# Where VectorE splits the last batch's squared activations: all of them behind the slots, none within the choice of experts

## Chip, cores and metric
One core of one Trainium2 chip runs the kernel. The metric is the time of one execution on the device in microseconds; the number for the kernel before is the median of three runs.

## The reference, cut to what matters
The input is 4 batches of 512 tokens with 512 channels. A bidirectional recurrence over the tokens gives `hidden_states`, on which this layer works:

```python
def _L0_ffn_ref(hidden_states, gate_w, bias_corr, up_w, down_w, shared_up_w, shared_down_w):
    E, G, TKG, K, D, H, HS, SCALE, CAP = 32, 8, 4, 4, 512, 256, 1024, 2.5, 256
    flat = hidden_states.reshape(T, D)
    scores = jax.nn.sigmoid(flat @ gate_w.T)
    topk_idx, topk_w = route_tokens(scores, bias_corr)   # 4 of 8 groups, then 4 of 32 experts
    e_flat = topk_idx.reshape(-1)
    pos = ...                                            # running number of the choice within its expert
    valid = pos < CAP
    xe = jnp.zeros((E, CAP, D)).at[e_flat, pos].set(flat[tok], mode='drop')
    h = relu2(jnp.einsum('ecd,ehd->ech', xe, up_w))      # relu2(x) = max(x, 0) ** 2
    ye = jnp.einsum('ech,edh->ecd', h, down_w)
    routed = ...                                         # gathered back, weighted and summed
    shared = relu2(hidden_states @ shared_up_w.T) @ shared_down_w.T
    return routed + shared
```

The kernel returns x plus this layer's result.

## The kernel before
All matrix products are made of three products of rounded parts: an operand is split into a high part (ScalarE, a copy to fp32r) and a low part (VectorE, the difference), and `three` multiplies high by high, high by low and low by high.

**First stage.** For each of 16 tiles (4 batches of 4 channel tiles) VectorE and ScalarE compute the recurrence; TensorE makes the gate's logits of a batch, turns its rows, and runs the shared layer: `up(b, j)` (L420) makes block j of eight (128 of the 1024 hidden channels by 512 tokens) into one of two ring buffers in PSUM, and `down` adds it up for four token tiles. For every block ScalarE runs `post(J)` (L630), J = 8 b + j: a ReLU out of the ring buffer (L641, it frees that buffer for `up` two uses later), a square into one of two buffers (L644), and the high part (L647 for the last batch, L655 for the others). VectorE's `h_low(J)` (L913) subtracts the high part from the square: this is the split of this document. Ahead of its square, `post(J)` waits for the split J - 2 (`wait(act, s_hl, J - 1)`, L643), since the square's buffer is then free.

**Routing of a batch.** VectorE's `choose(b)` (L966) computes scores, groups, the four experts of each token and a mask; TensorE's `positions(b)` (L455) counts from the mask with small matmuls; VectorE's `slots(b)` (L1029) makes of this the index `slot_of_choice`; GpSimd's `send(b)` (L1152) scatters the token rows to `slot_rows` in DRAM, sixteen indirect DMAs for each batch (L1170).

**The last batch, B - 1 = 3**, blocks 24 to 31. TensorE's order: `turn_rows`, the last `down` of batch 2, `up` of blocks 0 to 3, `positions`, `counts`, `up` of blocks 4 to 7, `last_down` (L445) for the token tiles 2 and 3 over all eight blocks, and the transposes of expert 0 (`turn_expert`, L472). ScalarE's: `post(24)`, `post(25)`, `sum_out` (L657, four copies out of PSUM), `post(26)` to `post(31)`, with one high part of expert 0's weights after `post(29)`. Here the high parts of all eight blocks are kept until `last_down`.

**Expert stage.** SyncE loads the first four experts' rows when all scatters have landed (L336). Then the loop over 32 experts runs with transposes, `expert_up`, `expert_down` on TensorE; high parts, ReLU, square and scaled results on ScalarE; low parts on VectorE; and GpSimd adds the results into DRAM by indirect DMA (L1198). The two remaining `last_down` come after the loop.

Each engine works through its own instructions in the order of the program; semaphores order the engines among each other.

Of the kernel before, what the change touches and what calls it, by code (L numbers as in the profile page):

```python
# [15 lines left out]
B, T, C = 4, 512, 512  # L16
# [10 lines left out]
NJ = HS // P  # L27
# [13 lines left out]
def adaln_moe_kernel(nc, xT, kT, xrow, cond, wdec, ubon, gateT, bias, upT, downT, supT, sdownT, out):  # L41
# [4 lines left out]
    with ctx:  # L46
# [203 lines left out]
        def last_h(x, j):  # L250

            return sup[x][:, :, j * P:(j + 1) * P]
# [560 lines left out]
        def _(dve):  # L813
            chain = [0]

            def link(ins):

                chain[0] += 1
                ins.then_inc(s_vec, 1)
                return chain[0]  # L820
# [4 lines left out]
            def after(n):  # L825
                dve.wait_ge(s_vec, n)
# [86 lines left out]
            def h_low(J):  # L913
                dve.wait_ge(s_hh, J + 1)
                if J // NJ == B - 1:
                    dve.tensor_tensor(last_h(1, J % NJ), hq[:, J % 2, :].rearrange("p (i t) -> p i t", i=NI),
                                      last_h(0, J % NJ).bitcast(FP), ALU.subtract).then_inc(s_hl, 1)
                    return
                dve.tensor_tensor(hl[:, J % 3, :], hq[:, J % 2, :], hh[:, J % 3, :].bitcast(FP),  # L919
                                  ALU.subtract).then_inc(s_hl, 1)  # L920
# [45 lines left out]
            def choose(b):  # L966
# [27 lines left out]
                for i in range(NI):  # L994
# [4 lines left out]
                after(link(dve.tensor_reduce(gmask[:, :, :], geq[:, :, :, :].rearrange("p i k g -> p i g k"), AX.X, ALU.add)))  # L999
                after(tt(ex[:, :, :].rearrange("p i (g x) -> p (i g) x", x=EG), scb[:, :, :].rearrange("p i (g x) -> p (i g) x", x=EG),  # L1000
                         gmask[:, :, :].rearrange("p i g -> p (i g)")[:, :, None].to_broadcast([P, NI * G, EG]), ALU.mult))
                if b == B - 1:
                    h_low(NJ * (B - 1))
                for i in range(NI):
                    last = link(dve.max(top[:, i, :], ex[:, i, :]))
                after(last)
                for i in range(NI):
                    last = link(dve.max_index(tix[:, i, :], top[:, i, :], ex[:, i, :]))
                after(last)
                if b == B - 1:  # L1010
                    h_low(NJ * (B - 1) + 1)
                after(link(dve.tensor_copy(tix16[:, :, :], tix[:, :, 0:K])))
                after(tt(eeq[:, :, :, :], tix16[:, :, :][:, :, :, None].to_broadcast([P, NI, K, E]),
                         expert16[:, :][:, None, None, :].to_broadcast([P, NI, K, E]), ALU.is_equal))
# [14 lines left out]
            def slots(b):  # L1029

                dve.wait_ge(s_pos, b + 1)
                pos = misc[:, P:P + NI * E].rearrange("p (i e) -> p i e", i=NI)
                after(link(dve.tensor_scalar(over[:, :, :], pos, float(CAP), float(2 * E * CAP), ALU.is_ge, ALU.mult)))
                dve.tensor_tensor(over[:, :, :], over[:, :, :], pos, ALU.add).then_inc(s_pint, 1)
                dve.wait_ge(s_pint, b + 1)
                after(tt(chosen[:, :, :, :], eeq[:, :, :, :], over[:, :, None, :].to_broadcast([P, NI, K, E]), ALU.mult))
                after(link(dve.tensor_reduce(chosum[:, :, :], chosen[:, :, :, :], AX.X, ALU.add)))
                dve.scalar_tensor_tensor(out=place_of[:, b, :].rearrange("p (i k) -> p i k", i=NI), in0=tix16[:, :, :],
                                         scalar=float(CAP), in1=chosum[:, :, :], op0=ALU.mult, op1=ALU.add).then_inc(s_place, 1)

            def spare_slots():

                dve.wait_ge(s_count, 1)
                link(dve.tensor_copy(ident_r[:, :], ident[:, :]))
                after(tt(spare[:, :].rearrange("p (e h) -> p e h", h=NS), slot[:, None, :].to_broadcast([P, E, NS]),
                         total[:, 0:E][:, :, None].to_broadcast([P, E, NS]), ALU.is_ge))
                dve.tensor_scalar(sparebits[:, :], spare[:, :], float(2 ** 30), None, ALU.mult).then_inc(s_spare, 1)

            for n in range(NT):
                s, c = divmod(n, NC)  # L1050
                wkv(n)
                if n == 0:
                    gate_parts()
                for q in SPLIT_AT.get(n, ()):
                    shared_weights_low(q)
                if s >= 1 and c == 0:
                    flat_low(n - 1)
                if s >= 1 and c == 1:
                    choose(s - 1)
                if s >= 1 and c == 3:  # L1060
                    slots(s - 1)
            wkv(NT)
            flat_low(NT - 1)
            choose(B - 1)
            h_low(NJ * (B - 1) + 2)
            slots(B - 1)
            h_low(NJ * (B - 1) + 3)
            spare_slots()
            for j in range(4, NJ):
                h_low(NJ * (B - 1) + j)  # L1070
# [179 lines left out]
```

## Time and profile before

| what | value |
|---|---|
| median of 3 runs | 557.49 us (556.32 to 557.68) |
| the profiled execution | 556.21 us, of which the span 554.5 us |
| TensorE busy | 427.8 us (77%) |
| VectorE busy | 396.1 us (71%) |
| ScalarE busy | 345.6 us (62%) |
| GpSimd busy | 213.6 us (39%) |
| mean granted clock of TensorE | 0.926 |

Times in the rows below are microseconds from the start of the span. The stretch around the change lies between 255 and 300 us; the loop over the experts fills 300 to some 500 us. Blocks follow one another on TensorE with overlap, so a row's duration is longer than the distance to the next row.

### The profile page before, as it was taken

How to read it: one execution, taken by the hardware profiler on the slowest of the kernel's cores; microseconds unless marked ns; L12 is line 12 of the kernel's file. 1: busy time of each engine (PE TensorE's matmuls, PEld its weight loads, DVE VectorE, ACT ScalarE, POOL GpSimd, SP SyncE). 2: the span in 40 equal slices, each digit the busy share in tenths (PEclk: the TensorE clock that was granted, in tenths of full speed). 3: DMA queues.
4: the chain of work that ended last, by engine and by line, in shares of the span. 5: the costliest groups of instructions: out<-in, count | busy, mean ns of one | idle time of the engine just before them, and what ended most of it. 6: DMA issues, size and time to landing. Idle time of an engine off the chain costs nothing. (4 is left out here: it accounts for less than half of the span.)

```text
span 554.5 us, 7867 instructions
## 1 busy us (share of the span) xinstructions
PE 427.8 (77%) x2365; PEld 356.3 (64%) x2365; DVE 396.1 (71%) x742; ACT 345.6 (62%) x524; POOL 213.6 (39%) x161
## 2 busy tenths in 40 slices
PE   0034692787879796989987999999999999996600
PEld 0023572564667575867865999999999999995500
DVE  5999789998899969995622776777767777772000
ACT  5655573764667574653732788888888888882000
POOL 1000000038500872037572256565565655543330
PEclk9997796987989899999988999999999999998955
DMA  7899873567821225008505897879997768775596
GB/s 246 332 337 387 336 277 154 216 249 234 258 57 43 75 72 76 2 4 313 97 16 212 277 303 273 254 273 265 276 309 257 267 240 260 211 238 118 73 176 127
DMA packets 46411, 113.58 MB, mean 205 GB/s; under 512 B 13653, under 2 KB 13781, under 8 KB 46320
## 3 DMA queue, kind: packets, MB, share of 16 engines
q1 hardware_dynamic: 22256, 73.15, 37.9%
q0 software_dynamic: 18192, 17.48, 18.0%
q10 hardware_dynamic: 5936, 22.63, 10.3%
q8 instruction: 12, 0.20, 0.1%
q14 instruction: 15, 0.12, 0.1%
HBM read 73.22 MB, written 69.21 MB: 257 GB/s over the span
## 5 line engine op out<-in xcount | busy, mean ns | idle before, releaser
L1170 POOL DMA_INDIRECT slot_rows<-token_rows,slot_of_choice x64 | 76.4, 1194 | 86.0 <-issue 53.5
L1198 POOL DMA_INDIRECT out_rows<-y,slot_token x36 | 64.7, 1798 | 57.8 <-ACT y L743 34.4
L1198 POOL DMA_INDIRECT half_sum<-y,slot_token x28 | 51.7, 1847 | 52.2 <-ACT y L743 47.9
L1074 DVE TENSOR_TENSOR parts<-work,parts 128x1024 fp32r<-128x1024 f32 x32 | 39.2, 1225 | 44.6 <-ACT parts L704 44.4
L743 ACT ACTIVATE y<-bank,slot_weight 128x512 f32<-128x512 f32 x64 | 44.0, 689 | 29.4 <-PE bank L362 22.8
L360 PE MATMUL bank<-shared_down,h_hi 128*128 128x512 f32 x96 | 42.6, 444 | 21.2 <-DVE h_lo L919 19.5
L360 PE MATMUL bank<-parts,shared_up 128*128 128x512 f32 x128 | 52.9, 413 | 3.6 <-ACT token_rows L685 2.2
L361 PE MATMUL bank<-parts,shared_up 128*128 128x512 f32 x128 | 51.6, 403 | 0.0
L362 PE MATMUL bank<-parts,shared_up 128*128 128x512 f32 x128 | 51.3, 401 | 0.0
L360 PE MATMUL bank<-parts,h_hi 128*128 128x512 f32 x128 | 50.3, 393 | 0.0
L361 PE MATMUL bank<-parts,h_hi 128*128 128x512 f32 x128 | 50.2, 392 | 0.0
L362 PE MATMUL bank<-parts,h_lo 128*128 128x512 f32 x128 | 49.9, 390 | 0.0
L1161 POOL IOTA token_rows<- 128x64 int32 x4 | 4.8, 1211 | 108.4 <-DMA slot_rows<-zeros 108.4
L360 PE MATMUL bank<-parts,gate_hi 128*32 128x512 f32 x16 | 8.1, 508 | 48.1 <-DVE parts L910 48.1
L362 PE MATMUL bank<-shared_down,h_lo 128*128 128x512 f32 x96 | 40.3, 420 | 0.0
L361 PE MATMUL bank<-shared_down,h_hi 128*128 128x512 f32 x96 | 40.2, 419 | 0.0
L1079 DVE TENSOR_TENSOR parts<-work,parts 128x1024 fp32r<-128x1024 f32 x32 | 39.0, 1218 | 1.5 <-ACT parts L709 1.5
L360 PEld LDWEIGHTS bank<-shared_down,h_hi 128*128 128x128 f32 x96 | 19.7, 205 | 30.3 <-DVE h_lo L919 24.0
L874 DVE TENSOR_TENSOR_SCAN work<-decay,work 128x512 f32<-128x512 f32 x32 | 39.0, 1219 | 0.0
L871 DVE TENSOR_TENSOR_SCAN work<-decay,work 128x512 f32<-128x512 f32 x32 | 38.9, 1217 | 0.0
L360 PE MATMUL bank<-xt,parts 128*128 128x256 f32 x128 | 37.7, 294 | 0.0
L360 PE MATMUL bank<-xt_odd,parts 128*128 128x256 f32 x128 | 37.2, 291 | 0.0
(167 smaller groups left out, 1265.1 us busy)
## 6 DMA issues: line engine op xcount, KB each, us to landing
slot_rows<-zeros ACTq DMA_DIRECT2D x7, 2560.0 KB, 12.9
slot_rows_in<-slot_rows SPq DMA_DIRECT2D x32, 560.0 KB, 5.8
work<-upT SPq DMA_DIRECT2D x32, 512.0 KB
work<-downT SPq DMA_DIRECT2D x32, 512.0 KB
work<-kT SPq DMA_DIRECT2D x16, 256.0 KB, 4.6
work<-xT SPq DMA_DIRECT2D x16, 256.0 KB, 3.7
half_sum<-zeros ACTq DMA_DIRECT2D x2, 2048.0 KB, 7.9
work<-half_sum SPq DMA_DIRECT2D x4, 1024.0 KB, 6.2
```

What stands on the lines that cost most here:

```text
L360: pe.matmul(dst, lhs[0], rhs[0], start=first, stop=False)
L361: pe.matmul(dst, lhs[0], rhs[1], start=False, stop=False)
L362: return pe.matmul(dst, lhs[1], rhs[0], start=False, stop=last)
L743: act.activation(yb[:, 2 * (u % 2) + h, :], ybank[h][:, :], ACT.Copy, scale=wx[:, u, h:h + 1]).then_inc(s_y, 1)
L871: return dve.tensor_tensor_scan(dst, decay(n), src, 0.0, ALU.mult, ALU.add)
L874: return link(dve.tensor_tensor_scan(x[:, ::-1], decay(n), x[:, ::-1], 0.0, ALU.mult, ALU.add))
L1074: dve.tensor_tensor(parts[u % 2][:, 1, 0:UPW], raw[:, u, 0:UPW], parts[u % 2][:, 0, 0:UPW].bitcast(FP), ALU.subtract).then_inc(s_upl, 1)
L1079: dve.tensor_tensor(parts[u % 2][:, 1, UPW:UPW + DNW], raw[:, u, UPW:UPW + DNW], parts[u % 2][:, 0, UPW:UPW + DNW].bitcast(FP), ALU.subtra ...
L1161: pl.iota(rowt[:, x, :, C + E:ROW].bitcast(I32), pattern=[[P, NI], [0, ROW - C - E]], base=b * T, channel_multiplier=1).then_inc(s_numbere ...
L1170: pl.indirect_dma_start(rows[:, :], bass.IndirectOffsetOnAxis(ap=place_of[:, b, i * K + k:i * K + k + 1], axis=0), rowt[:, x, i, :], None, ...
L1198: pl.indirect_dma_start(dst[:, :], bass.IndirectOffsetOnAxis(ap=token[:, e % RAW, h:h + 1], axis=0), yb[:, 2 * x + h, :], None, compute_op ...
```

## The change
VectorE's splits of the blocks 24 to 27 move. Before, split 24 stands in `choose` of the last batch ahead of the expert maxima, split 25 behind their indices, split 26 between `choose` and `slots`, and split 27 behind `slots`. After, all four stand in a row behind `slots` and ahead of `spare_slots`. Nothing is added or removed, and no other engine's program changes.

```diff
@@ -999,16 +999,12 @@
                 after(link(dve.tensor_reduce(gmask[:, :, :], geq[:, :, :, :].rearrange("p i k g -> p i g k"), AX.X, ALU.add)))
                 after(tt(ex[:, :, :].rearrange("p i (g x) -> p (i g) x", x=EG), scb[:, :, :].rearrange("p i (g x) -> p (i g) x", x=EG),
                          gmask[:, :, :].rearrange("p i g -> p (i g)")[:, :, None].to_broadcast([P, NI * G, EG]), ALU.mult))
-                if b == B - 1:
-                    h_low(NJ * (B - 1))
                 for i in range(NI):
                     last = link(dve.max(top[:, i, :], ex[:, i, :]))
                 after(last)
                 for i in range(NI):
                     last = link(dve.max_index(tix[:, i, :], top[:, i, :], ex[:, i, :]))
                 after(last)
-                if b == B - 1:
-                    h_low(NJ * (B - 1) + 1)
                 after(link(dve.tensor_copy(tix16[:, :, :], tix[:, :, 0:K])))
                 after(tt(eeq[:, :, :, :], tix16[:, :, :][:, :, :, None].to_broadcast([P, NI, K, E]),
                          expert16[:, :][:, None, None, :].to_broadcast([P, NI, K, E]), ALU.is_equal))
@@ -1062,9 +1058,9 @@
             wkv(NT)
             flat_low(NT - 1)
             choose(B - 1)
-            h_low(NJ * (B - 1) + 2)
             slots(B - 1)
-            h_low(NJ * (B - 1) + 3)
+            for j in range(4):
+                h_low(NJ * (B - 1) + j)
             spare_slots()
             for j in range(4, NJ):
                 h_low(NJ * (B - 1) + j)
```

## Rows read from the trace of the kernel before

**Rows 1.** Windows, TensorE alone: stretch and length, busy (instructions), granted clock, DMA share, GB/s.

```profile
107.00:110.00 3.00, 3.00 (x15) 1.00 1.02 419
121.00:124.00 3.00, 3.00 (x9) 0.50 1.01 384
284.00:288.00 4.00, 3.85 (x10) 0.57 0.07 16
302.00:304.50 2.50, 2.50 (x15) 0.50 1.00 398
330.00:500.00 170.00, 170.00 (x1182) 1.00 0.82 260
```

**Rows 2.** Timeline at the loop's start: start, duration, engine, instruction, [idle before <-releaser].

```profile
296.56 0.39 PE L362 MATMUL bank<-shared_down,shared_up 128*128 128x512 f32 x1
299.87 0.88 PE L483 MATMUL bank<-ident_for_slots,slot_rows_in 128*128 128x128 f32 x8 [2.92 <-DMA slot_rows_in<-slot_rows]
301.91 1.32 PE L483 MATMUL bank<-ident_for_slots,slot_rows_in 128*128 128x128 f32 x8 [1.17 <-DVE xt L1104]
...
307.48 0.35 PE L360 MATMUL bank<-xt_odd,parts 128*128 128x256 f32 x1
...
305.53 0.68 DVE L1104 TENSOR_TENSOR h_lo<-bank,xt_odd 128x512 fp32r<-128x512 f32 x1
```

**Rows 3.** Timeline of SyncE's queue: the load of the slot rows.

```profile
296.40 1.75 SPq L336 DMA_DIRECT2D slot_rows_in<-slot_rows  x4
```

**Rows 4.** Timeline of GpSimd: scatters of the last batch.

```profile
274.16 1.08 POOL L1170 DMA_INDIRECT slot_rows<-token_rows,slot_of_choice  x1 [3.05 <-ACT h_relu L641]
275.54 1.30 POOL L1170 DMA_INDIRECT slot_rows<-token_rows,slot_of_choice  x1 [0.30 <-issue]
...
294.17 0.97 POOL L1170 DMA_INDIRECT slot_rows<-token_rows,slot_of_choice  x1 [0.31 <-issue]
```

**Rows 5.** Timeline of VectorE in `choose` of the last batch.

```profile
263.85 0.69 DVE L916 TENSOR_TENSOR shared_up<-h_square,shared_up 128x512 fp32r<-128x512 f32 x1 [3.55 <-ACT shared_up L647]
...
266.57 0.69 DVE L916 TENSOR_TENSOR shared_up<-h_square,shared_up 128x512 fp32r<-128x512 f32 x1 [0.86 <-ACT shared_up L647]
...
268.43 0.23 DVE L1016 TENSOR_TENSOR r_mask<-r_pairs_of_choices 128x128 f16<-128x128 f16 x1
```

**Rows 6.** Timeline of VectorE around `slots` of the last batch.

```profile
270.26 0.69 DVE L916 TENSOR_TENSOR shared_up<-h_square,shared_up 128x512 fp32r<-128x512 f32 x1
270.87 0.28 DVE L1033 TENSOR_SCALAR r_beyond_capacity<-bank 128x128 f32<-128x128 f32 x1
...
272.95 0.18 DVE L1038 SCALAR_TENSOR_TENSOR slot_of_choice<-r_top_index,r_chosen_position 128x16 int32<-128x16 f16 x1
```

**Rows 7.** Timeline of TensorE around `positions` of the last batch.

```profile
269.78 0.19 PE L460 MATMUL bank<-r_mask,before 128*128 128x32 f16 x1
...
270.12 0.18 PE L463 MATMUL bank<-r_mask_sum,ones 128*128 128x32 f16 x1
...
270.27 0.48 PE L360 MATMUL bank<-parts,shared_up 128*128 128x512 f32 x1
```

**Rows 8.** Timeline of ScalarE in `post(26)` and `post(28)`.

```profile
268.93 0.63 ACT L644 ACTIVATE h_square<-h_relu 128x512 f32<-128x512 f32 x1
269.59 0.63 ACT L647 ACTIVATE shared_up<-h_square 128x512 fp32r<-128x512 f32 x1
...
273.29 0.60 ACT L641 ACTIVATE h_relu<-bank 128x512 f32<-128x512 f32 x1 [1.25 <-PE bank L362]
```

**Rows 9.** Timeline of VectorE: the split of block 28.

```profile
275.25 0.69 DVE L916 TENSOR_TENSOR shared_up<-h_square,shared_up 128x512 fp32r<-128x512 f32 x1 [1.02 <-ACT shared_up L647]
```

**Rows 10.** Timeline of TensorE: first matmuls after three pauses.

```profile
106.38 0.50 PE L360 MATMUL bank<-parts,shared_up 128*128 128x512 f32 x1 [1.53 <-ACT token_rows L685]
...
120.06 0.50 PE L360 MATMUL bank<-shared_down,h_hi 128*128 128x512 f32 x1 [1.81 <-DVE h_lo L919]
...
284.15 0.50 PE L360 MATMUL bank<-shared_down,shared_up 128*128 128x512 f32 x1 [2.73 <-DVE shared_up L916]
```

## The prediction
> **What bounds the kernel now.** I read the windows first, then the timelines of each engine around the change. From 330 to 500 us TensorE is busy for the whole 170.00 us at a granted clock of 1.00 [rows 1], so the expert loop is bound by TensorE and hands a shift of its start on to the end of the kernel one for one. What matters is therefore when the loop starts and how it gets going. It starts with TensorE's transposes of expert 0's rows at 299.87, after 2.92 us of idle, and what they wait for is the load of the slot rows; `last_down` for two token tiles had ended at 296.56 + 0.39 = 296.95 [rows 2]. SyncE issues that load at 296.40 [rows 3], after GpSimd's sixteen scatters of the last batch, which run from 274.16 to 294.17 + 0.97 = 295.14 [rows 4]. The first scatter starts 1.03 us after VectorE has written `slot_of_choice` (272.95 + 0.18 = 273.13) [rows 6]. So the chain ahead of the loop is: `choose` on VectorE, `positions` on TensorE, `slots` on VectorE, sixteen scatters, load, transposes. The change works at its head.
>
> **Part 1: the two splits inside `choose` go.** Each is one subtract of 0.69 us, and each also waited for ScalarE: 3.55 us ahead of the first, 0.86 us ahead of the second [rows 5]. Together 3.55 + 0.69 + 0.86 + 0.69 = 5.8 us of VectorE's time before the expert mask is written; with the overlap of neighbouring instructions some 5.6. The mask comes at 268.43 + 0.23 = 268.66 now [rows 5] and would come near 263.1. But nothing is gained from that: `positions` stands in TensorE's own order behind `up(B-1, 0)` to `up(B-1, 3)`, and TensorE reached it at 269.78 without any wait, 1.1 us after the mask was ready [rows 5, 7]. Those four blocks need only two ring buffers that ScalarE's ReLUs of blocks 24 and 25 free, and these are ahead of any wait on a split that is moved. So 0 us of the 5.6 arrive, and VectorE idles instead until 270.30.
>
> **Part 2: the split between `choose` and `slots` goes.** It stood at 270.26 to 270.95, and the first instruction of `slots` followed at 270.87 [rows 6]. The last matmul on which `slots` depends ends at 270.12 + 0.18 = 270.30 [rows 7]. Without the split VectorE starts at about 270.35: 0.5 us earlier. The index is then written at about 272.6 and the first scatter can start at 273.65 instead of 274.16. This is the whole gain on the chain of the rows: **-0.5 us**.
>
> **Part 3: the scatters, under eight splits instead of five.** Where GpSimd's scatter begins while VectorE is inside an instruction, it is longer by about what is left of that: the scatter at 275.54 took 1.30 against 0.97 for the undisturbed one [rows 4], and the split at 275.25 ends at 275.94, 0.40 into it [rows 9]. The sixteen now take 295.14 - 274.16 = 20.98 us, against 16 x 0.97 + 15 x 0.30 = 20.02 if none was disturbed: 0.96 us of excess. After the change the splits 24 to 31 all fall behind `slots`, against 27 to 31 now, so three more that can meet a scatter's start, each costing 0 to 0.6 us by where it falls. Laying the new times of the splits against scatters every 1.27 us gives an excess of 1.0 to 1.5 us. I take 0.1 us more than now; bounds -0.3 and +1.0.
> The Trainium skill (GPSIMD Engine Reference, Key points) says that GpSimd's SBUF interfaces contend with VectorE instructions that have two SBUF inputs, which these splits are. It speaks against the change. If every one of the three additional splits ran full length against GpSimd, it would be 2 us longer; the trace shows only the part at a scatter's start.
> Rows thus arrive at 299.87 - 0.5 + 0.1 = 299.45.
>
> **Part 4: a new wait on ScalarE, and behind it on TensorE.** `post(26)` squares only after split 24 (`wait(act, s_hl, J - 1)`), since the square's two buffers are shared. Now that square runs at 268.93 without any wait [rows 8]. After the change split 24 ends at about 272.6 + 0.6 = 273.2. So ScalarE stands from 268.9 to 273.25; then square 0.63, copy 0.63 and the ReLU of block 27 0.60 [rows 8] with the small overlaps end at 275.1. What is queued behind: `up(B-1, 4)` isn't touched, since the ReLU of block 26 precedes the wait; it is complete at 273.25 (the ReLU of block 28 starts then, at 273.29) [rows 8]. `up(B-1, 5)` needs the ring buffer that the ReLU of block 27 frees, and TensorE idles from 273.25 to 275.1: 1.85 us, where it now goes on without a pause. With 0.25 us for the slower first matmul of a burst this is **+2.1 us** on TensorE's side chain: up 5, 6, 7, their ReLU, square, copy, split, and `last_down`, which would end at 296.95 + 2.1 = 299.05 instead of 296.95. The cover for this is the 2.92 us in which TensorE waits for the rows. With the rows at 299.45 it still holds, with 0.4 us left. `spare_slots` comes some 3 us later, at 277, and isn't needed before the transposes.
>
> **Part 5: the clock.** After a long pause TensorE is granted half clock for some microseconds. Pauses of 1.81 and 2.73 us [rows 10] were followed by it (0.50 from 121 to 124, 0.57 on the mean of 284 to 288 [rows 1]), one of 1.53 us [rows 10] wasn't (1.00 from 107 to 110 [rows 1]). The same happens at the start of the loop: idle for 2.92 and 1.17 us, then 0.50 from 302 to 304.5 [rows 1, 2]. From the transposes at 299.87 to those of `expert_up(1)` at 307.48 it takes 7.61 us [rows 2]. One slow stretch costs about 1.7 us of matmul time: a mean of 0.57 over 4 us is 3.4 us at half clock. Here part of it falls on waits, and VectorE has expert 1's low parts, which `expert_up(1)` needs, at 305.53 + 0.68 = 306.2 only [rows 2], so that with the transposes behind it `expert_up(1)` can't begin before some 306.5 instead of 307.48: 0.95 us is gained at most. After the change `last_down` runs almost up to the transposes, the 2.9 us pause shrinks to 0.4, and the 1.17 us one is shorter than any that was followed by half clock. So **-0.95 us** more, if the slow stretch vanishes: -0.5 + 0.1 - 0.95 = -1.35. Since ScalarE's and VectorE's chain at the loop's start may hold it back, I take **-1.0 us** net; ends: -1.4 and -0.2.
> Whether the new pause of 1.85 us itself drops the clock is open: its nearest row, 1.81 us, did, which costs 1.7 us as above; the next shorter, 1.53, didn't [rows 10]. What decides there is not only the pause's length but how it lies, which no row tells.
>
> **Rivals.**
> *The clock drops in the new pause.* `last_down` then ends at 299.05 + 1.7 = 300.75, after the rows (299.45), and TensorE becomes the last to arrive at the loop: +0.9 us against 299.87, and -0.95 for the slow stretch that is gone. Sum about -0.1 us, from -0.3 to +0.4. For it: the row of 1.81. Against: the row of 1.53.
> *The other side, slower.* The same drop, and the loop's first matmuls run slow all the same, because after the transposes TensorE still waits 1.17 us for the first columns. Then +0.9 stays, with a stalled scatter up to +1.3 us. It decides from the point where `last_down` ends later than the rows land and the clock in 301 to 305 is 0.50. Against it: the pause of 1.53 us was followed by full clock [rows 1, 10].
> *The change reaches further.* If the executions of before that took 557.5 differ from the profiled one by slow stretches that the shorter pauses remove, the median falls by 2 us or more. For it: 557.68 and 556.32 lie 1.36 us apart, about one slow stretch. Against: nothing shows that these lie around the change.
> *The change does nothing of what it says.* If the split of block 26 and its wait weren't last ahead of `slots`, the chain would stay: 0 us. Rows 6 and 7 speak against it, as the pieces abut.
>
> **How the numbers follow.** The profiled execution took 556.21 us, of which 554.5 are the span and 1.7 lie around it; the median of the three runs, 557.49, is 1.28 above that. -1.0 gives 555.2 against the profiled execution, and 556.5 against the median, which I give, since the result is a median too. Chances: forecast 0.45, the clock rival 0.33, slower rival 0.08, the far-reaching one 0.12, nothing 0.02. The range takes the ends -1.4 and +1.3 from 557.49, wider below by the far-reaching case down to the level of the profiled execution: 555.1 to 558.4. A measurement of this kernel can tell about 0.3%, 1.7 us, from no change. Below -1.7 lies the far-reaching rival and a tail of the forecast: 0.19. Above +1.7 only a tail of the slower one: 0.05. Within: 0.76.
>
> **What would show it.** Right: VectorE idle from about 263.5 to 270.3 and `slots` starting at 270.35; mask at 263, `positions` still at 269.8; ScalarE idle from 268.9 to 273.2 ahead of the square of block 26; a TensorE pause of 1.9 us before `up(B-1, 5)`; first scatter at 273.65; `last_down` ending at 299 or, after a slow stretch near 276, at 300.75; transposes at 299.4 to 300.8; a granted clock of 1.00 from 302 to 305. Wrong: `positions` much earlier than 269.8 (Part 1 would be a gain), scatters longer in sum by over 1 us, or a steady part of the loop that is not 170 of 170 us busy.

## The result, and the profile after

| | before | after |
|---|---|---|
| median | 556.19 us (554.92 to 557.68, 11 runs) | 554.15 us (552.87 to 555.68, 11 runs) |
| ratio | | 0.9969, 95% interval 0.9957 to 0.9982 |
| span of the profiled execution | 554.5 us | 551.7 us |

The change makes the kernel 0.31% faster: 0.0031 x 556.19 = 1.7 us, with an interval from 1.0 to 2.4 us. (The ratio on record isn't the quotient of the two medians, which are 2.0 us apart; gains are given by the ratio throughout.) That is more than the forecast of 1.0 us, and the absolute time lies below the range, which began at 555.1 us.

In the two profiles the last batch's `positions` begins at 269.78 before [rows 7] and at 268.51 after. TensorE's first matmul of `up(B-1, 0)`, which lies ahead of every split that moves, is already as much ahead (258.90 before, 257.62 after), so 1.3 of the 2.8 us between the spans come from ahead of the change. From here on I therefore count from the first matmul of `positions` in each profile.

The timeline of the changed kernel around the change, in the order VectorE, ScalarE, GpSimd, SyncE's queue, TensorE (start, duration, engine, line, instruction, [idle before <-releaser]):

```profile
261.61 0.23 DVE L1012 TENSOR_TENSOR r_mask<-r_pairs_of_choices 128x128 f16<-128x128 f16 x1
...
269.06 0.29 DVE L1029 TENSOR_SCALAR r_beyond_capacity<-bank 128x128 f32<-128x128 f32 x1 [5.30 <-PE bank L463]
...
271.16 0.17 DVE L1034 SCALAR_TENSOR_TENSOR slot_of_choice<-r_top_index,r_chosen_position 128x16 int32<-128x16 f16 x1
271.25 1.28 DVE L916 TENSOR_TENSOR shared_up<-h_square,shared_up 128x512 fp32r<-128x512 f32 x2
...
272.03 0.63 ACT L644 ACTIVATE h_square<-h_relu 128x512 f32<-128x512 f32 x1 [4.41 <-DVE shared_up L916]
...
272.36 1.13 POOL L1166 DMA_INDIRECT slot_rows<-token_rows,slot_of_choice  x1 [2.53 <-issue]
...
275.25 1.46 POOL L1166 DMA_INDIRECT slot_rows<-token_rows,slot_of_choice  x1 [0.30 <-issue]
...
292.88 0.97 POOL L1166 DMA_INDIRECT slot_rows<-token_rows,slot_of_choice  x1 [0.30 <-issue]
...
295.12 1.75 SPq L336 DMA_DIRECT2D slot_rows_in<-slot_rows  x4
...
268.51 0.19 PE L460 MATMUL bank<-r_mask,before 128*128 128x32 f16 x1
...
273.86 0.50 PE L360 MATMUL bank<-parts,shared_up 128*128 128x512 f32 x1 [1.88 <-ACT h_relu L641]
...
286.68 0.50 PE L360 MATMUL bank<-shared_down,shared_up 128*128 128x512 f32 x1 [2.74 <-DVE shared_up L916]
...
297.49 0.39 PE L362 MATMUL bank<-shared_down,shared_up 128*128 128x512 f32 x1
298.37 0.88 PE L483 MATMUL bank<-ident_for_slots,slot_rows_in 128*128 128x128 f32 x8 [0.49 <-DMA slot_rows_in<-slot_rows]
300.41 1.10 PE L483 MATMUL bank<-ident_for_slots,slot_rows_in 128*128 128x128 f32 x8 [1.17 <-DVE xt L1100]
...
305.20 0.35 PE L360 MATMUL bank<-xt_odd,parts 128*128 128x256 f32 x1
```

The first five rows stand against [rows 5, 6, 8]: the mask is written at 261.8, 6.7 us ahead of `positions`, VectorE idles for 5.30 us once `choose` is done until TensorE's counts arrive, and after `slot_of_choice` come splits 24 and 25 in one row. ScalarE stood 4.41 us ahead of the square of block 26. The first scatter starts 272.36 - 268.51 = 3.85 us after `positions`, where it was 4.38 [rows 4, 7]; the sixteen take 293.85 - 272.36 = 21.49 us instead of 20.98. SyncE's load is issued 26.61 us after `positions`, as before (296.40 - 269.78 = 26.62) [rows 3, 7], and the transposes begin 29.86 us after it, instead of 30.09 [rows 2]. So what `slots` gained, the longer scatters took back, and 0.2 us arrived at the first transposes (in the second profiles of both kernels, shown below, 0.05 us: 29.92 against 29.97).

On TensorE the new pause is there (1.88 us ahead of 273.86). `last_down` ends at 297.88, that is 29.4 us after `positions` instead of 27.2. It began 286.68 - 268.51 = 18.2 us after `positions` instead of 284.15 - 269.78 = 14.4 [rows 7, 10], but ran for 11.2 us instead of 12.8. The pause ahead of the transposes is 0.49 us instead of 2.92 [rows 2]. From the transposes to `expert_up(1)` it takes 305.20 - 298.37 = 6.83 us, against 7.61 [rows 2].

The windows of the changed kernel, TensorE alone, columns as in [rows 1]:

```profile
275.00:278.00 3.00, 3.00 (x9) 0.50 0.07 13
288.00:292.00 4.00, 4.00 (x19) 1.00 0.07 16
302.00:304.50 2.50, 2.50 (x24) 1.00 1.02 420
330.00:500.00 170.00, 169.91 (x1180) 1.00 0.81 257
```

Half clock comes behind the new pause (0.50 from 275 to 278), but neither behind the pause of 2.74 us ahead of `last_down` (1.00 from 288 to 292, in the middle of `last_down`, of which [rows 1] had 0.57 from 284 to 288) nor at the start of the loop (1.00 from 302 to 304.5, where it was 0.50). The loop itself is still full.

In the sum, `expert_up(1)` comes 36.7 us after `positions` instead of 37.7: 1.0 us earlier. What is left between the spans is 1.3 us ahead of `positions` and 0.5 us behind `expert_up(1)`. Whether these two belong to the change is what a second profile of either kernel has to tell.

### The profile page after: what moved, and what is told of

The parts are those of the page before. It is cut to its first block and busy times, and to the rows that moved or that the text cites. A ratio compares the mean times of both kernels' runs of the same rounds, so it can differ in the third digit from the quotient of the medians.

```text
span 551.7 us, 7865 instructions
## 1 busy us (share of the span) xinstructions
PE 426.3 (77%) x2365; PEld 355.3 (64%) x2365; DVE 397.4 (72%) x742; ACT 345.7 (63%) x524; POOL 213.2 (39%) x161
## 5 line engine op out<-in xcount | busy, mean ns | idle before, releaser
L1070 DVE TENSOR_TENSOR parts<-work,parts 128x1024 fp32r<-128x1024 f32 x32 | 39.2, 1225 | 42.6 <-ACT parts L704 42.4
L360 PE MATMUL bank<-parts,shared_up 128*128 128x512 f32 x128 | 53.6, 419 | 4.7 <-ACT h_relu L641 2.6
L361 PE MATMUL bank<-parts,shared_up 128*128 128x512 f32 x128 | 52.2, 408 | 0.0
L362 PE MATMUL bank<-parts,shared_up 128*128 128x512 f32 x128 | 51.6, 403 | 0.0
L360 PEld LDWEIGHTS bank<-shared_down,h_hi 128*128 128x128 f32 x96 | 19.9, 207 | 29.8 <-DVE h_lo L919 23.3
```

The lines of the kernel that those rows point to most:

```text
L360: pe.matmul(dst, lhs[0], rhs[0], start=first, stop=False)
L361: pe.matmul(dst, lhs[0], rhs[1], start=False, stop=False)
L362: return pe.matmul(dst, lhs[1], rhs[0], start=False, stop=last)
L1070: dve.tensor_tensor(parts[u % 2][:, 1, 0:UPW], raw[:, u, 0:UPW], parts[u % 2][:, 0, 0:UPW].bitcast(FP), ALU.subtract).then_inc(s_upl, 1)
```

## Experiments

My theory was now: the gain is the full clock at the loop's start, which comes because the delayed `last_down` fills TensorE's wait for the rows. The rival: the chain of the rows, shortened at `slots` or in `choose`, pays.

### One part of the change alone: split 26

```diff
             choose(B - 1)
-            h_low(NJ * (B - 1) + 2)
             slots(B - 1)
+            h_low(NJ * (B - 1) + 2)
             h_low(NJ * (B - 1) + 3)
```

> Only split 26 moves behind slots; 24 and 25 stay within choose. Theory (most of the gain is TensorE's full clock at the start of the expert loop, which comes since the delayed last_down fills the pause ahead of the transposes): ScalarE and TensorE have no new wait, last_down ends some 27.2 us after positions as before, slots starts 0.5 us earlier, the pause ahead of the transposes stays over 2 us, the clock is again 0.50 for some 3 us after it. Time -0.2 to -0.5 us of before. Rival (the gain is the shorter chain of the rows, 0.5 us at slots, and the rest is chance in the stage before): the same gain as the change has, -1.7 us.

Measured: 0.9993 (0.9977 to 1.0009). The first scatter comes 3.85 us after `positions`, as in the changed kernel, and the scatters take 21.37 us. `last_down` ran without a slow stretch here and ended 25.5 us after `positions`; the pause ahead of the transposes grew to 4.34 us, and `expert_up(1)` came 38.5 us after `positions`. The shorter way to `slots` alone brings nothing that can be measured.

### The other part alone: the splits out of `choose`

```diff
-                if b == B - 1:
-                    h_low(NJ * (B - 1))
...
-                if b == B - 1:
-                    h_low(NJ * (B - 1) + 1)
...
             choose(B - 1)
-            h_low(NJ * (B - 1) + 2)
+            for j in range(3):
+                h_low(NJ * (B - 1) + j)
             slots(B - 1)
```

> Splits 24 and 25 move from within choose to behind it, with 26, still ahead of slots. Theory: the mask comes 5.6 us earlier and nothing follows, as positions stands behind four blocks of TensorE and comes at the same distance; 0 us (within 0.3), clock at the loop's start 0.50 as before. Rival (an earlier mask is worth something, for instance through GpSimd's or TensorE's order): positions or the first scatter is earlier by more than 0.5 us, and over 1 us is gained.

Measured: 0.9996 (0.9984 to 1.0008). The first scatter came 4.38 us after `positions`, the same as before, and the scatters took 20.98 us, the same as before. The mask that is ready over five microseconds early brings nothing that can be measured. `expert_up(1)` came 38.7 us after `positions`: 8.72 us from the transposes on, where the profile of before had shown 7.61.

### Both, without the new wait

```diff
             choose(B - 1)
-            h_low(NJ * (B - 1) + 2)
+            for j in range(2):
+                h_low(NJ * (B - 1) + j)
             slots(B - 1)
-            h_low(NJ * (B - 1) + 3)
+            for j in (2, 3):
+                h_low(NJ * (B - 1) + j)
```

The two splits within `choose` are gone as above.

> Splits 24 and 25 between choose and slots, where VectorE idles, 26 and 27 behind slots: the chain of the rows is as short as in the changed kernel, but ScalarE and TensorE have no new wait. Theory: first scatter 3.9 us after positions as in the changed kernel, last_down ends 27.2 us after positions, the pause ahead of the transposes is over 2 us, half clock at the loop's start; -0.3 to -0.5 us, so 0.7 to 1.2 us slower than the changed kernel. Rival (the chain of the rows pays, the pause on TensorE costs): as fast as the changed kernel or faster.

Measured: 0.9992 (0.9974 to 1.0009). Here the scatters took only 20.31 us, and the first transposes began 28.7 us after `positions`, over a microsecond earlier than in any of the kernels so far. Nothing of it reached the loop, as its timeline on TensorE shows, with the window behind it:

```profile
298.46 0.88 PE L483 MATMUL bank<-ident_for_slots,slot_rows_in 128*128 128x128 f32 x8 [1.58 <-DMA slot_rows_in<-slot_rows]
301.88 1.26 PE L483 MATMUL bank<-ident_for_slots,slot_rows_in 128*128 128x128 f32 x8 [2.53 <-DMA slot_rows_in<-slot_rows]
...
307.43 0.35 PE L360 MATMUL bank<-xt_odd,parts 128*128 128x256 f32 x1
```

```profile
302.00:304.50 2.50, 2.50 (x15) 0.50 1.02 410
```

The second transposes waited 2.53 us for expert 1's rows, and the clock was 0.50 again: 307.43 - 298.46 = 8.97 us to `expert_up(1)`, which came 37.7 us after `positions`, as in the profile of before. So the chain of the rows is hardly where the change's gain lies: with the chain as short or shorter, and without the delay of TensorE, the point estimate is 0.4 us, and the changed kernel has 1.7. The two intervals still overlap a little (0.9974 to 1.0009, and 0.9957 to 0.9982).

### The pause filled, in the kernel before

```diff
             for i in range(NS, NI):
                 last_down(i)
+            for _ in range(11):
+                pe.matmul(acc[0][:, :], last_h(0, 0)[:, 0, :], sdn[0][:, 0, :], start=True, stop=True)
             turn_expert(0, 0, 0)
```

> The kernel before with 11 more matmuls of 128x512 (0.23 us each, 2.5 us) between last_down and the transposes, into a bank that is overwritten later; no result depends on them. Nothing on VectorE changes. Theory: the pause of 2.9 us ahead of the transposes shrinks to some 0.4, the granted clock stays 1.00 from 300 to 305, and from the first transposes to expert_up(1) it takes 6.8 us instead of 7.6; -0.8 us of before. Rival (the gain comes through the rows, the clock's part is hidden behind ScalarE and VectorE): 0 us or slower.

Measured: 1.0009 (0.9993 to 1.0024). The clock wasn't held, as the timeline and the window show:

```profile
300.07 0.88 PE L483 MATMUL bank<-ident_for_slots,slot_rows_in 128*128 128x128 f32 x8 [1.81 <-DMA slot_rows_in<-slot_rows]
302.12 1.32 PE L483 MATMUL bank<-ident_for_slots,slot_rows_in 128*128 128x128 f32 x8 [1.17 <-DVE xt L1106]
...
308.77 0.35 PE L360 MATMUL bank<-xt_odd,parts 128*128 128x256 f32 x1
```

```profile
302.00:304.50 2.50, 2.38 (x14) 0.50 0.98 374
```

In this profile `last_down` had run at full clock and ended early, and eleven matmuls weren't enough: a pause of 1.81 us was left, half clock followed, and it took 8.70 us to `expert_up(1)`. So this run doesn't test the theory, and the 0.8 us expected of it didn't come. It shows that half clock can follow a pause of 1.81 us, and what the slow stretch costs when nearly all of it falls on matmuls. The next one fills both pauses; its two waits hold the filling ahead of `last_down` back until the accumulator is free and split 24 is there.

```diff
+            pe.wait_ge(s_accf, NI * (B - 1))
+            pe.wait_ge(s_hl, NJ * (B - 1) + 1)
+            for _ in range(11):
+                pe.matmul(acc[0][:, :], last_h(0, 0)[:, 0, :], sdn[0][:, 0, :], start=True, stop=True)
             for i in range(NS, NI):
                 last_down(i)
+            for _ in range(18):
+                pe.matmul(acc[0][:, :], last_h(0, 0)[:, 0, :], sdn[0][:, 0, :], start=True, stop=True)
             turn_expert(0, 0, 0)
```

> The kernel before, with 11 more matmuls of 128x512 ahead of last_down (its pause of 2.7 us) and 18 behind it, up to about where the rows land; no result depends on them, nothing else changes. The eleven alone behind last_down left a pause of 1.8 us, and half clock followed. Theory (half clock at the loop's start costs the kernel before 0.8 to 1.9 us, and TensorE's work right up to the rows takes it away): pause ahead of the transposes under 0.6 us, clock 1.00 from 299 to 305, transposes to expert_up(1) 6.8 us against 7.6 to 8.7; -1.3 us of before (-0.8 to -1.9). Rival (the change gains through the rows' way, the clock is beside the point): 0 us, and expert_up(1) as late after positions as before.

Measured: 0.9992 (0.9975 to 1.0009), and a second time:

> The kernel before with both pauses filled (11 and 18 matmuls), a second time. Its first comparison gave 0.9992 (0.9975 to 1.0009) although the profile showed expert_up(1) 0.9 us earlier than in the profile of before. Theory: ratio 0.997 to 0.9985, expert_up(1) 36.8 us after positions. Rival (the filling costs elsewhere what it gains): ratio 1.000 with the same profile at the loop's start.

Measured: 0.9985 (0.9969 to 1.0001). The timeline and the window of the first of them:

```profile
299.64 0.88 PE L483 MATMUL bank<-ident_for_slots,slot_rows_in 128*128 128x128 f32 x8 [0.33 <-DMA slot_rows_in<-slot_rows]
301.68 1.11 PE L483 MATMUL bank<-ident_for_slots,slot_rows_in 128*128 128x128 f32 x8 [1.16 <-DVE xt L1110]
...
306.47 0.36 PE L360 MATMUL bank<-xt_odd,parts 128*128 128x256 f32 x1
```

```profile
302.00:304.50 2.50, 2.41 (x23) 1.00 1.01 403
```

The pause is down to 0.33 us, the clock stays at 1.00, and it takes 6.83 us to `expert_up(1)`, to a hundredth the changed kernel's number. `expert_up(1)` comes 36.8 us after `positions` (36.7 in the second profile), again as in the changed kernel, with nothing moved on VectorE. That much is as the theory has it. In time the two comparisons give -0.4 and -0.8 us, and each interval just includes no change (the medians lie further apart, by 1.2 and 1.0 us). The -0.4 us miss the expected -0.8 to -1.9 us: the direct test on the kernel before shows the clock at the loop's start as the theory has it, but not the whole gain in time. From `expert_up(1)` to the end the two profiles need 247.1 and 247.0 us, the changed kernel 246.5; I know no cause for that. The profiles of the kernels with the same loop differ there by as much among themselves, from 246.2 to 247.3 us, so that the 0.5 us left open at the first pair of profiles can't be put down to the change either.

### The short chain and the filled pauses together

The kernel with 24 and 25 ahead of `slots`, and on TensorE:

```diff
+            pe.wait_ge(s_accf, NI * (B - 1))
+            pe.wait_ge(s_hl, NJ * (B - 1) + 1)
+            for _ in range(11):
+                pe.matmul(...)
             for i in range(NS, NI):
                 last_down(i)
+            for _ in range(15):
+                pe.matmul(...)
             turn_expert(0, 0, 0)
```

> Splits 24 and 25 between choose and slots, 26 and 27 behind slots, so that ScalarE has no new wait, and the two pauses filled with 11 and 15 matmuls. Theory: both parts of the gain without the delay of TensorE: first scatter 3.9 us after positions, full clock at the loop's start; -1.8 us of before (-1.3 to -2.4), as fast as the changed kernel within 0.7 us. Rival (the changed kernel gains by something in the new wait itself): clearly slower than the changed kernel, -0.5 us of before.

Measured: 0.9965 (0.9948 to 0.9981). Its timeline and window:

```profile
299.59 0.88 PE L483 MATMUL bank<-ident_for_slots,slot_rows_in 128*128 128x128 f32 x8 [0.89 <-DMA slot_rows_in<-slot_rows]
...
306.42 0.35 PE L360 MATMUL bank<-xt_odd,parts 128*128 128x256 f32 x1
```

```profile
302.00:304.50 2.50, 2.41 (x22) 1.00 1.01 396
```

Clock 1.00, 6.83 us, `expert_up(1)` 36.7 us after `positions`. This version has neither the changed kernel's wait on ScalarE nor its pause on TensorE, and it reaches the same time. The wait is thus not needed for the gain; that TensorE is at work until shortly before the rows land is what the two have in common. It differs from the kernel with 24 and 25 ahead of `slots` by the filling alone, and the ratio went from 0.9992 to 0.9965, about 1.5 us. The rows were hardly earlier here than in the kernel before (29.8 us after `positions`, where that kernel had 28.7): one scatter, which began while VectorE made a low part of the weights, took 2.03 us. Why the same filling is worth 1.5 us here and only 0.4 to 0.8 us with the splits as before stays open; the intervals are too wide to say that the two differ.

### Both kernels once more

> The kernel before, unchanged, for a second profile of it. Theory: its first profile was a mild case of half clock at the loop's start (7.6 us from the transposes to expert_up(1), against 8.6 to 8.7 in three kernels that share its timing there); most executions cost 8.6, so expert_up(1) comes some 38.6 us after positions, not 37.7. Ratio 1.000. Rival: 7.6 us is what it always takes, and 8.6 came by the edits.

Measured: 0.9999 (0.9983 to 1.0015). Timeline and windows of this second profile of before:

```profile
294.11 0.39 PE L362 MATMUL bank<-shared_down,shared_up 128*128 128x512 f32 x1
298.92 1.01 PE L483 MATMUL bank<-ident_for_slots,slot_rows_in 128*128 128x128 f32 x8 [4.42 <-DMA slot_rows_in<-slot_rows]
302.13 1.26 PE L483 MATMUL bank<-ident_for_slots,slot_rows_in 128*128 128x128 f32 x8 [2.20 <-DMA slot_rows_in<-slot_rows]
...
308.16 0.35 PE L360 MATMUL bank<-xt_odd,parts 128*128 128x256 f32 x1
```

```profile
288.00:292.00 4.00, 4.00 (x19) 1.00 0.06 15
302.00:304.50 2.50, 2.37 (x14) 0.50 1.03 422
```

`last_down` ran at full clock this time (1.00 from 288 to 292) and ended early, the pause was 4.42 us, and the transposes themselves were already slow (1.01 us instead of 0.88). The second transposes waited 2.20 us for expert 1's rows. It took 9.24 us to `expert_up(1)`, which came 308.16 - 268.95 = 39.2 us after `positions`.

> The changed kernel, unchanged, for a second profile and a second comparison. Theory: again no half clock at the loop's start, 6.8 us from the transposes to expert_up(1), which comes 36.7 us after positions, whether or not the clock drops in the new pause; ratio 0.997 (0.9955 to 0.998). Rival: the first profile was a lucky one, the half clock comes at the loop's start here too (7.6 us or more).

Measured: 554.64 us against 555.95, ratio 0.9977 (0.9966 to 0.9989). The changed kernel's second profile:

```profile
275.02 0.50 PE L360 MATMUL bank<-parts,shared_up 128*128 128x512 f32 x1 [1.88 <-ACT h_relu L641]
...
299.59 0.88 PE L483 MATMUL bank<-ident_for_slots,slot_rows_in 128*128 128x128 f32 x8 [0.56 <-DMA slot_rows_in<-slot_rows]
301.63 1.11 PE L483 MATMUL bank<-ident_for_slots,slot_rows_in 128*128 128x128 f32 x8 [1.16 <-DVE xt L1100]
...
306.43 0.35 PE L360 MATMUL bank<-xt_odd,parts 128*128 128x256 f32 x1
```

```profile
275.00:278.00 3.00, 2.98 (x9) 0.70 0.08 12
288.00:292.00 4.00, 4.00 (x18) 1.00 0.06 15
302.00:304.50 2.50, 2.41 (x22) 1.00 1.00 395
```

Here the new pause is 1.88 us again, half clock follows again (0.70 on the mean of 275 to 278), the pause ahead of `last_down` is again followed by full clock, `last_down` ends 29.4 us after `positions`, and `expert_up(1)` comes 306.43 - 269.67 = 36.8 us after it. And `positions` stands at 269.67, not at 268.51, and in the second profile of before at 268.95: the 1.3 us ahead of it in the first pair of profiles say nothing about the change.

Side by side, from `positions` to `expert_up(1)`, and from the transposes:

| kernel | last_down ends | transposes | expert_up(1) | from the transposes |
|---|---|---|---|---|
| before | 27.2 | 30.1 | 37.7 | 7.61 |
| before, second profile | 25.6 | 30.0 | 39.2 | 9.24 |
| splits out of `choose` | 26.9 | 30.0 | 38.7 | 8.72 |
| split 26 alone | 25.5 | 29.9 | 38.5 | 8.59 |
| 24 and 25 ahead of `slots` | 27.2 | 28.7 | 37.7 | 8.97 |
| second pause filled in part | 28.0 (the filling) | 29.8 | 38.5 | 8.70 |
| changed | 29.4 | 29.9 | 36.7 | 6.83 |
| changed, second profile | 29.4 | 29.9 | 36.8 | 6.84 |
| both pauses filled | 29.6 (the filling) | 30.0 | 36.8 | 6.83 |
| the same, second profile | 29.6 (the filling) | 29.9 | 36.7 | 6.83 |
| 24 and 25 ahead of `slots`, both filled | 29.0 (the filling) | 29.8 | 36.7 | 6.83 |

The kernels in which TensorE has nothing to do for 1.5 us or more ahead of the rows need 7.6 to 9.2 us to get going, and vary; those that pause for 0.9 us or less need 6.83 or 6.84 each time. The first three rows of the table have a mean of 38.5 us for `expert_up(1)`, the changed kernel 36.7: 1.8 us, near the 1.7 and 1.3 us of the two comparisons.

### Beyond the change

Since the mask is ready over six microseconds before `positions`, TensorE's order can give way:

```diff
-            for j in range(4):
+            for j in range(2):
                 up(B - 1, j)
             positions(B - 1)
             counts()
-            for j in range(4, NJ):
+            for j in range(2, NJ):
                 up(B - 1, j)
```

> The changed kernel with positions and counts on TensorE behind two blocks of up instead of four. Theory (the mask is there 5.6 us before positions, which stands in TensorE's order): positions is 5 us earlier; GpSimd then is what the scatters wait for (it adds the batch before and numbers the rows until some 1.3 us after where positions was), so the first scatter comes some 2.3 us after the old place of positions instead of 3.9; last_down no longer delayed since split 24 comes early; rows and last_down then arrive together; -3 us of before (-2 to -4). Rival (the scatters or the load take up what is gained): under 1 us better than the changed kernel.

Measured: 553.25 us against 556.58, ratio 0.9954 (0.9938 to 0.9970). `positions` ran at 263.3, and the first scatter followed at 270.96, right behind GpSimd's numbering. TensorE has no pause ahead of `up(B-1, 5)` any more, so `last_down` ended at 294.25, 2.0 us before the transposes at 296.24; half clock and 8.04 us came back. Since `positions` itself has moved, I count from the first matmul of `up(B-1, 0)` here: 258.90 in the kernel before, 257.82 in this one. From there the transposes came 2.6 us earlier than before, `expert_up(1)` 2.1 us (46.5 us instead of 48.6).

In the next version GpSimd also sends the last batch ahead of adding the shared sums:

```diff
-                if b >= 1:
+                if 1 <= b < B - 1:
                     add_shared(b - 1)
                 send(b)
+                if b == B - 1:
+                    add_shared(b - 1)
```

> As the one before, and GpSimd sends the last batch's rows before it adds the shared sums of the batch ahead. Theory: first scatter 5 us earlier than in the kernel before, rows land before last_down ends, TensorE goes on from last_down into the transposes without a pause; the start of the loop is then set by TensorE, about 3 us earlier than before, at full clock: -4 us of before (-3.3 to -5). Rival (TensorE's last_down was the bound already): no faster than the one before.

Measured: 552.67 us against 556.58, ratio 0.9939 (0.9918 to 0.9960). The last one fills the pause ahead of `last_down` there:

```diff
+            pe.wait_ge(s_accf, NI * (B - 1))
+            for _ in range(11):
+                pe.matmul(acc[0][:, :], last_h(0, 0)[:, 0, :], sdn[0][:, 0, :], start=True, stop=True)
             for i in range(NS, NI):
                 last_down(i)
```

> The kernel with early positions and early scatters, plus 11 matmuls of 128x512 in the pause ahead of last_down, so that it runs at full clock. There last_down (12.8 us with a slow stretch, 11.2 without) had become what the first transposes wait for. Theory: last_down ends 1.6 us earlier, the transposes begin some 296 us instead of 297.3 in the profile; but expert 1's rows landed at 299.5 there and hold the second transposes, so at most half of it arrives: -0.5 to -1.0 us of that version, 0.992 to 0.993 of before. Rival (that landing is the bound): as fast as that version, 0.994.

Measured: 0.9942 (0.9919 to 0.9965), no better than without the filling. The timelines and windows on TensorE, first without it, then with it:

```profile
297.25 0.80 PE L483 MATMUL bank<-ident_for_slots,slot_rows_in 128*128 128x128 f32 x8
299.56 0.88 PE L483 MATMUL bank<-ident_for_slots,slot_rows_in 128*128 128x128 f32 x8 [1.51 <-DMA slot_rows_in<-slot_rows]
```

```profile
299.00:303.00 4.00, 3.44 (x31) 1.00 1.06 319
```

```profile
293.70 0.88 PE L483 MATMUL bank<-ident_for_slots,slot_rows_in 128*128 128x128 f32 x8
297.17 0.88 PE L483 MATMUL bank<-ident_for_slots,slot_rows_in 128*128 128x128 f32 x8 [2.59 <-DMA slot_rows_in<-slot_rows]
```

```profile
298.00:302.00 4.00, 4.00 (x23) 0.57 1.06 336
```

The filling did move the first transposes 3.5 us ahead, from 297.25 to 293.70 (2.2 us of that come from earlier in the profile), but the second ones wait for expert 1's rows in both, 1.51 and then 2.59 us. That was the rival: the next limit is the landing of expert 1's rows. There is a second cost: behind the longer wait the clock fell again (0.57 from 298 to 302, where it was 1.00 without the filling), and from the second transposes to `expert_up(1)` it took 5.79 us instead of 4.43. Counted from `up(B-1, 0)`, the second transposes began within 0.2 us of each other, and `expert_up(1)` came 1.2 us later with the filling (45.8 us instead of 44.6). Why expert 1's rows can be used only 3.5 to 4.3 us after those of expert 0 (297.17 and 293.70 with the filling; 299.56 and, on VectorE, 295.22 without), I didn't test. The version with early positions and early scatters, at 0.6% below the kernel before, is the fastest of the study together with this one. By the point estimate it beats the changed kernel too; the two intervals overlap by a hair.

## Why the prediction missed

**Part 1 (the splits within `choose`) held.** The mask came over five microseconds early, nothing followed, and the experiment with that part alone gave 0.9996.

**Part 2 (-0.5 us at `slots`) held in size**: 0.53 us at the first scatter. **Part 3 was undersized.** I took 0.1 us for the scatters' excess; it was 0.51 and 0.53 in the two profiles (21.49 and 21.51 against 20.98), within its bounds of -0.3 and +1.0. It used up all of Part 2 at SyncE's load. The scatters that were longer are those that began inside a split: that at 275.25 took 1.46 us, where the split of block 27 had begun at 275.17. Not every such scatter was longer: the one at 277.01 began 0.03 us into a split and took 0.97 us, and there it was the split that took 0.76 us instead of 0.69. The Trainium skill says that GpSimd's shared SBUF interfaces contend with VectorE instructions that have two SBUF inputs (GPSIMD Engine Reference, Key points); the trace agrees in the direction, but with the additional splits the scatters took 0.5 us more, not the 2 us of full overlap.

**Part 4 (a new wait, +2.1 us for `last_down`) held in its waits, and by luck in its sum.** ScalarE waited 4.41 us, TensorE 1.88 us (1.85 forecast). But `last_down` began 3.8 us later after `positions` and not 2.1, since half clock followed the new pause, and then ran for 11.2 us instead of 12.8, since none followed the pause ahead of it. The two errors cancel to the 2.2 us at its end. (Of the 0.25 us for the first matmul of a burst, the trace shows 0.11: behind the new pause the second one starts 0.34 us after the first, where 0.23 is the rule at full clock.) Against the second profile of before, in which `last_down` had no slow stretch either, it ends 3.8 us later.

**The level is the term that put the time outside the range.** I subtracted from 557.49 us, the median of three runs, though the profiled execution of the same kernel stood 1.28 us lower. Eleven runs, these three among them, gave 556.19, and later sets of 16 to 35 runs 555.7 to 556.6. That is 1.3 us of the 2.35 us between the forecast of 556.5 and the measured 554.15. With 557.49 as the true level, even the 2.0 us between the medians would have led to 555.4, inside the range; with 556.2 and -1.0 the forecast would have been 555.2, and the range would have reached below 554.15.

**Part 5, the price of the slow stretch at the loop's start, was undersized, and the gain of 1.0 us with it.** The direction held: no half clock there. But I priced the slow stretch from one profile, 7.61 us against an estimated 6.65, and took 1.0 us net for the whole change. The time with full clock is 6.83 us, and the slow start costs 0.8, 1.9 or 2.4 us more (7.61, 8.72 and 9.24), depending on how the slow stretch falls and on expert 1's rows. The one profile that I had was the mildest of them; against it alone the changed kernel gains 0.78 us at this place, less than the 0.95 that I had put there. The mean of what the profiles show for the whole way from `positions` is 1.8 us, the measured gain 1.7 and, in the second comparison, 1.3 us, against the 1.0 of the forecast. Part 5 also ranked the pauses by length, 1.81 us as followed by half clock and 1.53 us not. Length alone doesn't decide it, as the last section shows.

**Two slips in the numbers of the range.** +1.3 us from 557.49 is 558.8, not 558.4, and the chances of 0.19 below and 0.05 above were worked out for 1.7 us on either side of no change, not for the two ends of the range. Neither bears on the miss, which is at the lower end.

**The rivals.** The clock did drop in the new pause, in both profiles, as the row of 1.81 us had it. The forecast's case assumed that it would not, and the rival that it would delay the loop to 300.75; neither came. I had left the slow stretch behind the second pause, the one ahead of `last_down`, as it was in both sums, and it was gone. The slower rival didn't come; the one that reaches further may have come in part: the kernel before loses up to 1.5 us more at the loop's start than its first profile showed (39.2 against 37.7 us to `expert_up(1)`). How often it does isn't shown.

**What stays open.** That TensorE's work up to the rows brings the gain is seen in each profile at the loop's start, and the time of the filled kernel with the short chain agrees with it; the time of the filled kernel with the splits as before doesn't confirm its size, so the cause is in part argued. It also stays open how the gain divides between the clock and the landing of expert 1's rows: in the second profile of before both fell together. And the filled kernel, whose profile is the changed kernel's at the loop's start, gained 0.4 and 0.8 us where the changed one gained 1.7 and 1.3.

## What to carry to other kernels

Where an engine waits for data at the seam between two stages, look at how long it has been idle when the data come: here work that ended 2.2 us later let the next stage get going sooner, and with TensorE idle for 0.49 us instead of 2.92 the stage ran at full clock. A stretch at half clock can't be priced from one profile; take two or three of the same kernel, or bound it by how much of it can fall on matmuls. And ahead of shortening the way to a small matmul, look where it stands in TensorE's order: the 5.5 us or so by which VectorE's mask came earlier were worth nothing that could be measured until `positions` moved too; that version is 2.6 us faster than the kernel before, by the point estimates some 0.8 us more than the changed kernel.

## What was not expected of the hardware

Pauses of the same length on TensorE were not always followed by half clock: 2.74 us ahead of `last_down` was in the first profile of before (0.57) and wasn't in its second (1.00), nor in either of the changed kernel, where a slow stretch had come some microseconds earlier. The same 2.7 us were followed by full clock where split 26 alone was moved, and in the kernel with eleven matmuls behind `last_down`. Pauses of 1.8 to 1.9 us came out both ways too. Half clock followed twice ahead of `up(B-1, 5)` in the changed kernel, and once ahead of the transposes. But the pause of 1.77 to 1.82 us near 120 us, which [rows 10] have with 1.81 us and half clock, is in all profiles, and in five of them (splits out of `choose`; one pause filled; both pauses filled, in its two profiles; short chain with filling) the matmuls behind it ran at full clock. With the splits out of `choose`:

```profile
121.71 0.50 PE L360 MATMUL bank<-shared_down,h_hi 128*128 128x512 f32 x1 [1.81 <-DVE h_lo L919]
```

```profile
122.00:124.50 2.50, 2.50 (x12) 1.00 1.01 395
```

So the length of the pause alone doesn't tell whether half clock follows, for 1.8 us as little as for 2.7. The pause of 1.53 us shortly before it was followed by full clock in every profile. The stage up to `positions` ended between 268.5 and 270.6 us over the profiles in which `positions` wasn't moved, a spread that is more than the whole effect of the change.
